# Attention: where the query squares, the rotation and the epsilon stand in a unit's step

### What does this kernel compute?

```python
q = _rms_norm(q, qn_w)          # y = q * rsqrt(mean(q * q) + EPS), times (1 + w)
k = _rms_norm(k, kn_w)
q = q * cos + _rotate_half(q) * sin
k = k * cos + _rotate_half(k) * sin
q = q * Dh ** (-0.5)
...
scores = jnp.where(mask[None, None, None], scores, jnp.finfo(jnp.float32).min)
att = jax.nn.softmax(scores, axis=-1).astype(x.dtype)
ctx = jnp.einsum('bhgtk,bhkd->bhgtd', att, v)
out = ctx.reshape(B, H, T, Dh).transpose(0, 2, 1, 3).reshape(B, T, H * Dh)
return out @ Wo.T
```

### Which lines change?

On ScalarE the squares of unit l move behind the key copy and the exponentials of unit l-3, and they wait for the rotation of their unit (q_rot) in place of its projection. On VectorE the rotation waits for the projection (q_proj) in place of the squares. The epsilon of unit l moves to the head of VectorE's step l+1, and GpSimd's power waits for it through a new semaphore, q_eps. TensorE fills a bank again after the squares (q_sq) in place of the rotation.

```diff
--- before.py
+++ after.py
@@ -506,7 +506,7 @@
 
 
 UNITS = B * HKV
-PROJ, TURN, SCORE, TURNP, CTX, OUTP, GATE = 0, 2, 3, 6, 7, 8, 8
+PROJ, SUMS, TURN, SCORE, TURNP, CTX, OUTP, GATE = 0, 1, 2, 3, 6, 7, 8, 8
 NORM = 1
 KEYS, VALUES = 2, 3
 
@@ -544,7 +544,7 @@
         ctx_view = ctx_b[:, :].rearrange("p (w h q) -> p h w q", w=2, q=BLK)
 
         q_proj, k_proj, v_proj = (sem(s) for s in ("q_proj", "k_proj", "v_proj"))
-        q_sq, k_sq, q_rot, k_rot, x_added = (sem(s) for s in ("q_sq", "k_sq", "q_rot", "k_rot", "x_added"))
+        q_sq, k_sq, q_eps, q_rot, k_rot, x_added = (sem(s) for s in ("q_sq", "k_sq", "q_eps", "q_rot", "k_rot", "x_added"))
         k_window, v_window = ([sem(f"{x}_window{b}") for b in range(B)] for x in "kv")
         q_chain, k_chain, q_ready, k_ready = (sem(s) for s in ("q_chain", "k_chain", "q_ready", "k_ready"))
         q_turn, k_turn, q_hi, k_hi, v_hi, q_lo, k_lo, v_lo = (
@@ -678,9 +678,9 @@
                         if u.g == 2:
                             e.wait_ge(k_rot, u.tile + 1)
                         elif u.g == 3:
-                            e.wait_ge(q_rot, u.n - 1)
+                            e.wait_ge(q_sq, u.n - 1)
                         elif not (isinstance(u.n, int) and u.n == 0):
-                            e.wait_ge(q_rot, u.n)
+                            e.wait_ge(q_sq, u.n)
                         project(e, u, k.wq, slice(u.g * QW, (u.g + 1) * QW), proj_b[1 if u.g == 2 else 0]).then_inc(q_proj, 1)
                     t = own(j, l, KEYS, part)
                     if t:
@@ -700,7 +700,7 @@
                     t = own(j, l, VALUES, part)
                     if t:
 
-                        e.wait_ge(q_rot, t.tile * HKV + 3)
+                        e.wait_ge(q_sq, t.tile * HKV + 3)
                         project(e, t, k.wkv, slice(HKV * DH, 2 * HKV * DH), proj_b[1]).then_inc(v_proj, 1)
                     if part == "first" and l < 2:
 
@@ -713,7 +713,7 @@
                             e.wait_ge(k.w_lo[n], 16)
                     if part == "last" and l == NORM + 3:
 
-                        e.wait_ge(q_rot, TPB * UNITS)
+                        e.wait_ge(q_sq, TPB * UNITS)
                         e.wait_ge(v_lo, TPB * B)
                         for kd in range(KD):
                             ln.transpose(e, 0, kd)
@@ -748,14 +748,6 @@
 
                         s.wait_ge(q_turn, u.n + 1)
                         nc.scalar.activation(qT[:, HI], turn_view, ACT.Copy).then_inc(q_hi, 1)
-                    u = unit(j, l, PROJ, part)
-                    if u:
-
-                        s.wait_ge(q_proj, u.n + 1)
-                        bk = proj_b[1 if u.g == 2 else 0]
-                        for h in range(G):
-                            r = nc.scalar.activation(sq[:, u.par, h], bk[:, h * DH:(h + 1) * DH], ACT.Square, accum_out=ss[:, u.g, h:h + 1])
-                        r.then_inc(q_sq, 1)
                     t = own(j, l, KEYS, part)
                     if t:
 
@@ -770,6 +762,14 @@
                             ex = nc.scalar.activation(pr[:, u.g, i, :], score_b[:, i * P:(i + 1) * P], ACT.Exp,
                                                       bias=nmax[:, u.g, i:i + 1], accum_out=den[:, u.g, i:i + 1])
                         ex.then_inc(exped, 1)
+                    u = unit(j, l, PROJ, part)
+                    if u:
+
+                        s.wait_ge(q_rot, u.n + 1)
+                        bk = proj_b[1 if u.g == 2 else 0]
+                        for h in range(G):
+                            r = nc.scalar.activation(sq[:, u.par, h], bk[:, h * DH:(h + 1) * DH], ACT.Square, accum_out=ss[:, u.g, h:h + 1])
+                        r.then_inc(q_sq, 1)
                     t = own(j, l, 0, part)
                     if t:
 
@@ -817,6 +817,11 @@
                     return r
 
                 def steps(j, l, part):
+                    u = unit(j, l, SUMS, part)
+                    if u:
+
+                        v.wait_ge(q_sq, u.n + 1)
+                        nc.vector.tensor_scalar(ss[:, u.g], ss[:, u.g], DH * RMS_EPS, None, ALU.add).then_inc(q_eps, 1)
                     u = unit(j, l, CTX, part)
                     if u:
 
@@ -847,8 +852,7 @@
                     u = unit(j, l, PROJ, part)
                     if u:
 
-                        v.wait_ge(q_sq, u.n + 1)
-                        nc.vector.tensor_scalar(ss[:, u.g], ss[:, u.g], DH * RMS_EPS, None, ALU.add)
+                        v.wait_ge(q_proj, u.n + 1)
                         if not (isinstance(u.n, int) and u.n < 2):
 
                             v.wait_ge(q_chain, u.n * 2 - 3)
@@ -936,9 +940,11 @@
                     nc.gpsimd.memset(kT[:, b, 0, :, :, 0:BLK], 0.0).then_inc(zeroed, 1)
                     nc.gpsimd.memset(vown[:, b, 1], 0.0).then_inc(x_added, 1)
 
-                def normalise(first, second, sums, chain, n, done):
+                def normalise(first, second, sums, chain, n, done, ready=None):
 
                     nc.gpsimd.tensor_tensor(first, first, second, ALU.add).then_inc(chain, 1)
+                    if ready:
+                        p.wait_ge(ready, n + 1)
                     nc.gpsimd.tensor_tensor(sums, sums, k.mhalf[:, 0:G], ALU.pow).then_inc(chain, 1)
                     p.wait_ge(chain, 2 * n + 2)
                     nc.gpsimd.tensor_tensor(first.rearrange("p (h d) -> p h d", d=DH), first.rearrange("p (h d) -> p h d", d=DH),
@@ -955,7 +961,7 @@
                     if u:
 
                         p.wait_ge(q_rot, u.n + 1)
-                        normalise(m1[:, u.g], m2[:, u.par], ss[:, u.g], q_chain, u.n, q_ready)
+                        normalise(m1[:, u.g], m2[:, u.par], ss[:, u.g], q_chain, u.n, q_ready, q_eps)
                     t = own(j, l, 0, part)
                     if t:
 
```

### What does the profiler show before the change?

One profiled execution on the slowest core, in us unless ns is written; L12 is line 12 of the kernel. 1 busy time (PEld: TensorE's weight loads), 2 busy tenths in 40 slices (PEclk: granted clock), 3 DMA queues, 4 the chain that ended last, 5 costly groups with the idle time before them and its releaser, 6 DMA issues. The chain is left out here.

```text
span 664.9 us, 13749 instructions
## 1 busy us (share of the span) xinstructions
PE 589.6 (89%) x4376; PEld 405.9 (61%) x4376; DVE 543.0 (82%) x984; ACT 415.0 (62%) x1547; POOL 467.2 (70%) x432
## 2 busy tenths in 40 slices
PE   3869899778999999999999999999998787887893
PEld 1335656546777777777776777777777544554561
DVE  5885554567888888988888888888897599999997
ACT  3423344566787777777777787787777364555542
POOL 2998200779788888888888888888886256575750
PEclk9989999999999999999999999999999999989896
DMA  8899700011001001001001001100000000000001
GB/s 299 180 166 128 96 0 1 0 26 25 10 17 25 8 16 24 8 16 24 8 16 24 8 16 24 23 6 18 16 0 17 3 7 1 1 32 0 33 1 63
DMA packets 26600, 22.97 MB, mean 35 GB/s; under 512 B 16336, under 2 KB 21712, under 8 KB 26448
## 3 DMA queue, kind: packets, MB, share of 16 engines
q1 hardware_dynamic: 23696, 14.27, 8.3%
q0 software_dynamic: 2880, 8.39, 8.2%
HBM read 22.92 MB, written 2.10 MB: 38 GB/s over the span
## 5 line engine op out<-in xcount | busy, mean ns | idle before, releaser
L952 POOL TENSOR_TENSOR pr<-pr,rden 128x512 f32<-128x512 f32 x64 | 66.7, 1042 | 51.8 <-DVE rden L860 51.8
L617 PE MATMUL outb<-wo,cT 128*128 128x256 f16 x768 | 94.5, 273 | 2.5 <-DVE cT L824 2.3
L757 ACT ACTIVATE sq<-proj 128x128 bf16<-128x128 f32 x256 | 67.4, 278 | 45.3 <-PE proj L602 45.3
L602 PE MATMUL proj<-wq,xnT 128*128 128x512 f16 x384 | 93.5, 379 | 0.6 <-PEq L274 0.6
L770 ACT ACTIVATE pr<-score_k,nmax 128x128 f32<-128x128 f32 x256 | 91.8, 392 | 3.0 <-DVE nmax L834 3.0
L617 PEld LDWEIGHTS outb<-wo,cT 128*128 128x128 f16 x768 | 73.9, 98 | 23.6 <-DVE cT L824 8.9
L941 POOL TENSOR_TENSOR m<-m,l1xn 128x512 f32<-128x512 f32 x64 | 81.4, 1271 | 1.9 <-DVE l1xn L813 1.9
L944 POOL TENSOR_TENSOR m<-m,ss 128x512 f32<-128x512 f32 x64 | 66.6, 1041 | 5.0
L750 ACT ACTIVATE qT<-turn_q 128x512 f16<-128x512 f32 x64 | 38.2, 597 | 43.5 <-PE turn_q L673 43.5
L942 POOL TENSOR_TENSOR ss<-ss,mhalf 128x4 f32<-128x4 f32 x64 | 65.2, 1019 | 0.0
L770 ACT ACTIVATION_READ_ACCUMULATOR pr<-score_k,nmax 128x1 f32 x256 | 59.4, 232 | 0.0
(11 more groups left out here) (160 smaller groups left out, 1449.0 us busy)
## 6 DMA issues: line engine op xcount, KB each, us to landing
vwin<-vown SPq DMA_DIRECT2D x32, 128.0 KB, 2.3
x_sb<-in_x SPq DMA_DIRECT2D x4, 512.0 KB, 8.6
wq<-in_wq POOLq DMA_DIRECT2D x4, 512.0 KB, 7.6
wo<-in_wo POOLq DMA_DIRECT2D x4, 512.0 KB, 10.4
wf<-in_wf POOLq DMA_DIRECT2D x4, 512.0 KB, 13.4
kT<-kT SPq DMA_DIRECT2D x14, 128.0 KB, 2.6
x<-x_sb SPq DMA_DIRECT2D x3, 512.0 KB, 2.9
gu_raw<-in_wgu SPq DMA_DIRECT2D x2, 704.0 KB, 6.4
```

The lines of the kernel that those rows point to most:

```text
L602: mm = e.matmul(bk[:, :], k.xnT[:, xs, kd, tokens(u)], w[:, ws, kd, cols], start=(kd == 0 and i == 0), stop=(kd == KD - 1 and i == 2))
L617: mm = e.matmul(out_b[u.b][:, 0:D], cT[:, cs, h].rearrange("p w q -> p (w q)"), k.wo[:, ws, u.g * G + h, :], start=(u.g == 0 and h == 0 an ...
L757: r = nc.scalar.activation(sq[:, u.par, h], bk[:, h * DH:(h + 1) * DH], ACT.Square, accum_out=ss[:, u.g, h:h + 1])
L952: nc.gpsimd.tensor_tensor(pr[:, u.g], pr[:, u.g], rden[:, u.g].unsqueeze(2).broadcast_to([P, 4, P]), ALU.mult).then_inc(normed, 1)
```

### How fast was the old version?

| what | before |
|---|---|
| median of 3 runs | 663.33 us (662.65 to 666.48) |
| the profiled execution, its time / its span | 666.71 us / 664.9 us |
| mean granted TensorE clock | 0.979 of full |
| TensorE busy / VectorE busy | 589.6 us (89%) / 543.0 us (82%) |
| ScalarE busy / GpSimd busy | 415.0 us (62%) / 467.2 us (70%) |
| squares of the queries on ScalarE (line 757), 256 of 128x128 | 67.4 us, 278 ns each, and 53.0 us reading the sums |
| exponentials on ScalarE (line 770), 256 of 128x128 | 91.8 us, 392 ns each, and 59.4 us reading the sums |
| epsilon on VectorE (line 851), 64 of 128x4 | 39.0 us, 609 ns each |

### Did it help?

| what | before | after |
|---|---|---|
| median | 664.65 us (662.65 to 666.48, 6 runs) | 706.31 us (705.11 to 714.13, 6 runs) |
| the profiled execution's span | 664.9 us | 703.3 us |
| mean granted TensorE clock | 0.979 | 0.983 |
| squares of the queries on ScalarE, 256 | 278 ns each | 277 ns each |
| epsilon on VectorE, 64 | 609 ns each | 533 ns each |

The account below looks back on a forecast made before the run. The prediction took a ring of rotation, squares and epsilon through VectorE and ScalarE, longer than TensorE's work, to bound the kernel; 3.35 us more a tile over 16 tiles adds 54 us, giving 717 us, range 695 to 734.

Parts of the forecast that it names:

- The main cause: ScalarE's four query squares, 1.14 us a unit, now wait for VectorE's rotation, and VectorE idles for them in every unit.
- TensorE close to its limit, VectorE right behind: Attention stretch before the change: TensorE busy 349 of 360 us, VectorE 309; TensorE sets the pace only narrowly.
- The removed waits: TensorE's waits for exponentials, 6.3 us, and keys' low half, 6.9 us: at most some 13 us removed, giving nothing back.
- The ring's idle time: VectorE idle for squares between rotation and epsilon: 1.2 + 1.2 + 2.4 + 2.0 = 6.8 us a tile.
- The term that was mis-sized: VectorE's net growth per tile: 6.8 us idle in place of 3.45, so 3.35 more; 54 us over 16 tiles.
- The way to the other side: VectorE's slack absorbs its idle time, TensorE alone sets the tile, 13 us come off: 650 us; faster by over 1% 0.06.

### Why was the prediction right, and where its size was off?

**The main cause.** The changed kernel takes 706.31 us in place of 664.65 because the query squares, 1.14 us in each of 64 units, moved to where next to nothing of VectorE's work can run beside them. They wait for VectorE's rotation, ScalarE has its exponentials done by then, and both the epsilon at the head of VectorE's next step and ScalarE's next context copy stand behind them. VectorE's four waits for ScalarE grew from 47.3 to 90.2 us of a stretch of 360 us, and a tile from 24.2 to 27.0 us. With the squares of two of the four heads left out of both kernels the change costs 20.5 us (671.05 against 650.6), about half.

**TensorE close to its limit, VectorE right behind.** Said, and right. In the kernel before TensorE is busy 349 of 360 us. With half of the squares left out there, a tile shrinks from 24.2 to 23.30 us and TensorE is busy in all of it, so it had 0.9 us a tile to give, some 14 us in all. With the epsilon moved alone VectorE's work shrank from 309 to 291 us of 360, but TensorE's waits stayed, and so did the time, at 664.72 us. So what the change could take off was small from the start.

**The removed waits.** The prediction allowed at most 13 us for TensorE's waits for exponentials and keys, and said that nothing of it would come through. The two fell from 13.2 to 4.0 us, and TensorE waited 21.8 us for the context's low half instead, and 7.7 us for that of the probabilities. The gain went into new waits.

**The ring's idle time.** The ring is one round of dependent work: VectorE's rotation, ScalarE's squares, then the epsilon at the head of VectorE's next step. The prediction put VectorE's idle time in it at 6.8 us a tile. Read from one tile after: 1.12 us in each of two units (1.2 forecast), 2.15 where the key squares follow (2.4), 1.77 where the value copy follows (2.0), and 0.62 ahead of the keys' low half, for which the forecast had no term; together 6.78. That the sums agree so closely is luck: the parts that it named came out 0.64 us smaller, and the wait for the keys, which the change only halved, made up for it.

**The term that was mis-sized.** The prediction took the epsilons at their old cost. In the tile of 24.2 us of the kernel before, the five epsilons (four of queries, one of keys) hold VectorE for 0.55 + 0.60 + 0.90 + 0.81 + 0.11 = 2.97 us, each taken from its start to the start of the next instruction. In a tile after they hold it for 0.62 + 1.16 + 0.07 + 0.13 + 0.07 = 2.05 us. The five before, and the five after:

```profile
384.69 0.64 DVE L851 TENSOR_SCALAR ss<-ss 128x4 f32<-128x4 f32 x1 [0.86 <-ACT sq L757]
...
387.12 0.69 DVE L865 TENSOR_SCALAR kss<-kss 128x4 f32<-128x4 f32 x1 [0.46 <-ACT km L778]
...
391.38 0.99 DVE L851 TENSOR_SCALAR ss<-ss 128x4 f32<-128x4 f32 x1
...
397.88 0.90 DVE L851 TENSOR_SCALAR ss<-ss 128x4 f32<-128x4 f32 x1
...
402.57 0.17 DVE L851 TENSOR_SCALAR ss<-ss 128x4 f32<-128x4 f32 x1
```

```profile
391.09 0.71 DVE L824 TENSOR_SCALAR ss<-ss 128x4 f32<-128x4 f32 x1 [1.12 <-ACT sq L771]
...
397.96 1.25 DVE L824 TENSOR_SCALAR ss<-ss 128x4 f32<-128x4 f32 x1 [1.12 <-ACT sq L771]
...
405.64 0.16 DVE L824 TENSOR_SCALAR ss<-ss 128x4 f32<-128x4 f32 x1
...
411.69 0.22 DVE L869 TENSOR_SCALAR kss<-kss 128x4 f32<-128x4 f32 x1 [2.15 <-ACT km L778]
...
413.08 0.15 DVE L824 TENSOR_SCALAR ss<-ss 128x4 f32<-128x4 f32 x1
```

That is 0.92 us a tile that the forecast left in. Against it, the tile of 24.2 us idles about 3.1 us rather than the average of 3.45 that the forecast took off. Net, a tile grew by 2.81 us where 3.35 was forecast, and the time by 41.7 us in place of 54, to 706 in place of 717.

What an epsilon on 128x4 numbers costs, 0.15 to 1.25 us, goes by what GpSimd is doing. The one at 424.95 in the changed kernel ends at 426.20, and the GpSimd addition that started at 424.91 ends at 426.18. So it is with every epsilon of the queries in both kernels that starts inside an addition or a product of GpSimd: it ends 0.02 to 0.04 us behind it. At 405.64, with GpSimd idle, an epsilon takes 0.16 us. The Trainium skill, "SBUF — State Buffer", section "Who interferes with whom", says that VectorE and GpSimd share one pair of SBUF ports as an exclusive lock, which the one that issues first keeps for its whole instruction, and that tensor_scalar is among the operations that can contend for it. This trace agrees for additions and products, with the numbers above, but not for GpSimd's power on 128x4 numbers, beside which one epsilon in each tile of the kernel before takes some 0.17 us, as if GpSimd were idle, here at 378.37:

```profile
378.15 1.02 POOL L942 TENSOR_TENSOR ss<-ss,mhalf 128x4 f32<-128x4 f32 x1
```

```profile
378.37 0.17 DVE L851 TENSOR_SCALAR ss<-ss 128x4 f32<-128x4 f32 x1
```

After the change more epsilons fall where GpSimd is itself waiting for them (the median went from 678 to 166 ns).

**The way to the other side.** The prediction named 650 us, if VectorE's slack took up the new idle time. It did not: the ring is a chain of dependences, and VectorE's idle time was about 3 us a tile before against 6.8 after. A tile set by TensorE alone was seen only in the kernel before with half of the squares left out, at 650.6 us.

**Which part of the change.** With only the epsilon a step later the kernel took 664.72 us, level with before. With the exponentials ahead but the rotation behind the squares it took 725.88; with the rotation ahead but the squares ahead of the exponentials, 852.66; with both, 706.31. Moving the epsilon from the head of the step to behind the query half took the time to 721.17 us and did not free VectorE, which then waited 46.7 us for ScalarE's context copy behind the same squares. So the epsilon's place is not the cause; the order of squares, exponentials and rotation is. The squares and the rotation read the same PSUM bank, and the kernel keeps them one after the other. Running them side by side was not tried, and neither was a place for the squares later in ScalarE's next step, so what that would give stays open. The Trainium skill, "PSUM — Partial Sum Buffer", section "PSUM bank collisions raise a hardware error", says that two engines may not access one bank on the same partitions at once, reads included; no run here shows it.

### What carries over to other kernels?

When two engines hand work to and fro, write down one round of it as a chain, with what each engine does in its own order, and add it up: no unit takes less than this round, however idle the engines look. An instruction that moves behind its neighbour's work costs its full length if the neighbour's next work, in program order, waits for it; here 1.14 us of squares became 1.12 us of idle time. And an operation's price belongs to its place: here the same epsilon costs 0.16 or 1.25 us, by what GpSimd is doing at that moment.

### What did the runs show of the hardware that had not been expected?

In the kernel with the rotation ahead of the squares and the squares ahead of the exponentials, 852.66 us, the granted TensorE clock was lower through most of the attention. Busy time by engine in two stretches of that run (PE, PEld, DVE, ACT, POOL, clock, DMA):

```profile
200.00:300.00 100.00, 76.17 (x528) 53.43 (x527) 55.64 (x120) 50.93 (x238) 55.51 (x53) 0.88 0.06 12
300.00:400.00 100.00, 76.38 (x545) 53.97 (x544) 54.75 (x117) 50.49 (x231) 58.26 (x56) 0.90 0.06 12
```

TensorE waits for the exponentials there in nearly every unit, up to 4.5 us at a time, and the mean of the granted clock between its two levels is 0.88 and 0.90 of full. In the changed kernel, where its longest wait in the attention was 1.7 us between 150 and 510 us, the clock stayed at 1.00. TensorE was busy 653.8 us of that run's span for the same 4376 matmuls that kept it busy for 598.0 us in the changed kernel. How much of the lower clock ended up in the time was not measured by itself.
